# Value projections moved ahead of the attention, row maxima spread evenly, and a layer norm's products moved from VectorE to GpSimd

## The chip, the cores and the metric

One Trainium2 chip, all 8 cores. Each core computes one of the 8 sequences of the batch with the same program, without exchange. The time is the device time in microseconds of the slowest core; a kernel's time is the median over runs.

## The reference

For each sequence of 2048 tokens of width 1024 (16 heads of 64; a query and a key of rank 4 and one of rank 8 each; a hidden width of 3072):

```
xn = layernorm(x);  v = xn @ Wv.T
q1, k1 = xn @ Wq1.T, xn @ Wk1.T            # 4 per head
q2, k2 = xn @ Wq2.T, xn @ Wk2.T            # 8 per head
logits = (q1 . k1) * (q2 . k2) * 32**-0.5, causal
x = x + softmax(logits) @ v @ Wo.T + bo
g = layernorm(x) @ wg.T;  u = layernorm(x) @ wu.T    # int weights / 127
x = x + (silu(g) * u) @ wd.T
```

## The kernel before

Everything is held transposed (features on partitions, tokens along the row) and in four chunks of 512 tokens. The product of the two low-rank scores is made one product of rank 32 by expanding queries and keys; a 33rd row of the expanded query carries the negative row maximum, so that the scores come out ready for the exponential. Heads go in pairs, so a chunk has eight pairs; G = 8c + p counts pair p of chunk c. The program has three phases.

**Projection phase.** For each chunk: the first layer norm, the three projections (L611), and sixteen expansion steps (L624 to L628) that end in a copy on ScalarE (`exsc`) and a product on VectorE (`Q`, `K`). Between a step's matmuls stand those of the value projection (`values`, L644), for the value units in `V_FIRST`: each unit is 8 matmuls of 512 columns and one copy of ScalarE into `VO`. Chunks 0 and 1 have 8 units each (four matmuls a step), chunk 2 has 4 (two a step), chunk 3 none. Chunk 3's first eight steps also make the first eight rounds of maxima, for pairs 0 and 1.

**Attention in slots.** Chunk c's stage has 8 pairs of NK[c] = 4(c+1) slots, one per block of 128 keys: 32, 64, 96 and 128 slots. In a slot TensorE makes, in this order: the scores (`scores`, L708, with the mask L674) into one PSUM area that ScalarE must have read for the slot before (`Pt`, L902); a round of maxima (`maxima`, L660) for a later pair into another area that VectorE must have reduced for the round before (`reduce_round`, L983); the weighing of the values for the slot before (`weigh`, L727); a share of filling work; and what second round of maxima the slot has. `slot_rounds` gives pair p's slots the rounds of pair p + 2. Pair G has 4 (G // 8 + 1) rounds, so pairs 0 to 5 of a stage have one round in each slot, and pairs 6 and 7, which serve the next chunk, have one more for every NK[c]: 8 rounds in 4 slots in stage 0, 12 in 8 in stage 1, 16 in 12 in stage 2, none in stage 3. When a pair is done SyncE turns its maxima into a row by a DMA ahead of its scores.

**Filling work** (`fill_units`, sections in a fixed order, `SECTIONS`). Section 0, laid through stage 0, holds the 12 value units of `V_LATER` (L744, evicted by ScalarE at L918), with the matmuls that spread the softmax's sums (`rb`, L757) between. Section n > 0, laid through stage n (section 4 after the last slot, the tail), works for chunk n - 1: the output projection (`wo`, L768), the second layer norm's sums (`mean`, `sq`, L779), and then for chunks 1 to 3 the down-projection of the chunk before, units 5 to 7 (9 weight tiles, 72 matmuls, L802), for chunk 0 `rest` units without matmuls; then gate and up (L790) and the first down-projections. `share` spreads the units evenly over the slots, and `done_in` tells the other engines in which slot they come to a unit's result.

**The second layer norm.** ScalarE copies the mean (`mean2`, L924) and makes the reciprocal root (`rstd2`, L928, L930). GpSimd subtracts the mean from each of eight blocks into two buffers (`centre2`, L537), VectorE multiplies each with the root into `xn2` (the `apply` units, L1067). Block m's subtraction waits for the product of block m - 2. The first eight matmuls of gate 0 wait for one block each.

**GpSimd's queue.** It goes through the weight tiles in the order of their use: for tile t it waits until tile t - RING (RING = 10) is used, issues the load (L573, L575), and for some tiles writes the converted weights back (L555) for later chunks. `centre2` stands in this queue behind the load of the tile ten after the last of `wo`, the products of gate and up (`gated`, L542) behind the load of the tile ten after their up tile. What stands behind a waiting instruction there waits with it.

Of the kernel before, what the change touches and what calls it, by code (L numbers as in the profile page):

```python
# [102 lines left out]
NCH = 4  # L103
# [2 lines left out]
SLOT0 = [0, 32, 96, 192, 320]  # L106
CARRY = (4, 5, 6, 7)

V_FIRST = {0: range(8), 1: range(8), 2: range(4), 3: range(0)}
V_LATER = [(2, u) for u in range(4, 8)] + [(3, u) for u in range(8)]  # L110
N_VFIRST = 20


def a_rounds(G):

    return [(qt, rd) for qt in range(4) for rd in range(G // 8 + 1)]


def slot_rounds(c, p, i):

    G = 8 * c + p + 2
    if G >= 8 * NCH:
        return []
    r = a_rounds(G)
    lo, hi = i * len(r) // NK[c], (i + 1) * len(r) // NK[c]
    return [(G, k) for k in range(lo, hi)]

# [4 lines left out]

def base_section(n):

    if n == 0:
        return [("val", c, u, 8, 8) for (c, u) in V_LATER]
    c = n - 1
    s = []  # L140
    if c == NCH - 1:
        s += [("down", c - 1, 4, 24, 24), ("rb", c, 7, 4, 1)]
    elif c > 0:
        s += [("down", c - 1, 4, 24, 24)] + [("rest", c, k, 0, 2) for k in range(3)]
    else:
        s += [("rest", c, k, 0, 4) for k in range(12)]
    s += [("wo", c, m, 8, 8) for m in range(8)]
    s += [("mean", c, 0, 8, 8), ("sq", c, 0, 8, 8), ("rest", c, 20, 0, 4), ("rstd", c, 0, 0, 0)]
    if c > 0:
        s += [("down", c - 1, 5, 24, 24)]  # L150
        s += [("apply", c, kt, 0, 1) for kt in (0, 1, 2)]
        s += [("down", c - 1, 6, 24, 24)]
        s += [("apply", c, kt, 0, 1) for kt in (3, 4, 5)]
        s += [("down", c - 1, 7, 24, 24)]
        s += [("apply", c, kt, 0, 1) for kt in (6, 7)]
    else:
        s += [("rest", c, 21, 0, 16)]
        s += [("apply", c, kt, 0, 6) for kt in range(8)]
    for hc in range(24):
        s += [("gate", c, hc, 8, 8), ("up", c, hc, 8, 8)]  # L160
    s += [("down", c, m, 24, 24) for m in range(8) if c == NCH - 1 or m not in CARRY]
    return s


def section(n):


    base = base_section(n)
    if n == NCH:
        return base  # L170
    due = [G for G in SPREAD if SLOT0[n] <= SPREAD[G] < SLOT0[n + 1]]
    total = sum(u for (_, _, _, _, u) in base) + len(due)
    out, at = [], 0
    for g in base:
        while due and at >= (SPREAD[due[0]] - SLOT0[n]) * total / NS[n]:
            G = due.pop(0)
            out.append(("rb", G // 8, G % 8, 4, 1))
            at += 1
        out.append(g)
        at += g[4]  # L180
    return out + [("rb", G // 8, G % 8, 4, 1) for G in due]
# [16 lines left out]
RING = 10  # L198
# [14 lines left out]

def share(c, n):

    total = sum(u for (_, _, _, _, u) in SECTIONS[c])
    return total * n // NS[c]

# [21 lines left out]
def build():  # L240
# [168 lines left out]
    with nc.Block() as block:  # L409
# [99 lines left out]
        def _(e):  # L509
# [18 lines left out]
                    ks = slice(k * 512, (k + 1) * 512)  # L528
                    e.tensor_sub(xf[c % 2][:, ks], xf[c % 2][:, ks], mean1[c % 2]).then_inc(p_cen, 1)

            def centre2(c):

                e.wait_ge(ln2_mean, c + 1)
                for m in range(8):
                    if m >= 2:
                        e.wait_ge(ln2_app, 8 * c + m - 1)
                    e.tensor_sub(cen[m % 2], resid[c % 2][m], mean2).then_inc(ln2_cen, 1)  # L537

            def gated(c, m):
                wait_bank_read(e, ("gate", c, m))  # L540
# [23 lines left out]
            for t, k in enumerate(TILE_SRC):  # L564
                slot = t % RING
                if t >= RING:
                    e.wait_ge(tile_mm, t - RING + 1)
                    if t - RING in KEPT:
                        e.wait_ge(st_ring[slot], 16 * KEPT[t - RING])
                if t in STORED:  # L570

                    e.wait_ge(st_ring[STORED[t] % RING], 16 * KEPT[STORED[t]])
                    e.dma_start(out=ring[slot], in_=wscr[k // 2][:, k % 2, :]).then_inc(ld_ring[slot], 16)  # L573
                else:
                    e.dma_start(out=ring[slot], in_=weight_tile(k)).then_inc(ld_ring[slot], 16)  # L575
                if t - LAG in KEPT:
                    write_back(t - LAG)
                for c in range(NCH):

                    if t == TILE_NO["wo", c, 7, 0] + RING:  # L580
                        centre2(c)
                    for m in range(24):

                        if t == TILE_NO["up", c, m, 0] + RING:
                            gated(c, m)
# [371 lines left out]
        def _(e):  # L957
# [80 lines left out]

            def section_vec(key):
                kind, c, m = key  # L1040
                if kind in ("rest", "rstd", "up", "val"):
                    return
                fb = f_bank(key) if key in BANK_NO else None
                res = resid[c % 2]
                if kind == "rb":
                    b = (8 * c + m) % 2
                    e.wait_ge(rb_mm, 8 * c + m + 1)
                    if c > 0:
                        wait_tile(e, "wo", c - 1, 7)
                    e.tensor_mul(attn[m][0:64, :], un[b][0:64, 0:512], fb[0:64, :])  # L1050
                    e.tensor_mul(attn[m][64:128, :], un[b][64:128, 512:1024], fb[64:128, :]).then_inc(f_sem(key), 1)
                elif kind == "wo":
                    wait_tile(e, "wo", c, m)
                    e.wait_ge(ld_res[m], 16 * (c + 1))
                    e.scalar_tensor_tensor(res[m], fb, bo_sb[:, m:m + 1], res[m],
                                           ALU.add, ALU.add).then_inc(f_sem(key), 1)
                    wait_bank_read(e, key)
                    e.tensor_copy(xn2[m], res[m]).then_inc(r_cast, 1)
                elif kind == "sq":
                    e.wait_ge(st_mm, 2 * c + 2)  # L1060
                    wait_bank_read(e, ("mean", c, 0))
                    e.tensor_sub(rstd2, fb, rstd2).then_inc(f_sem(key), 1)
                elif kind == "apply":
                    if m == 0:
                        e.wait_ge(ln2_rstd, c + 1)
                    e.wait_ge(ln2_cen, 8 * c + m + 1)
                    e.tensor_mul(xn2[m], cen[m % 2], rstd2).then_inc(ln2_app, 1)  # L1067
                elif kind == "gate":
                    e.wait_ge(g_tanh, 24 * c + m + 1)
                    if m >= 2:  # L1070
                        e.wait_ge(h_mul, 24 * c + m - 1)
                    e.scalar_tensor_tensor(act_g[m % 2], th[m % 2], 1.0, fb,  # L1072
                                           ALU.add, ALU.mult).then_inc(f_sem(key), 1)
                elif kind == "down":
                    wait_tile(e, "down", c, m, 2)
                    e.tensor_add(res[m], res[m], fb).then_inc(f_sem(key), 1)  # L1076
# [41 lines left out]
```

## Time and profile before

| | |
|---|---|
| median of 3 runs | 1218.78 us (1217.73 to 1221.46) |
| the profiled execution | 1226.38 us |
| its span on the slowest core, core 7 | 1224.8 us, granted clock 0.948 |
| spans of the other cores | 1207.4 to 1220.7 us |
| TensorE busy | 1100.1 us (90%) |
| VectorE busy | 637.2 us (52%) |
| ScalarE busy | 549.1 us (45%) |
| GpSimd busy | 432.2 us (35%) |

All rows are of core 7, in microseconds from the start of its span. PE is TensorE, DVE VectorE, ACT ScalarE, POOL GpSimd. A granted clock of 1.00 is 2.4 GHz, of 0.50 1.2 GHz; a number between is the mean over the stretch. Stage 0 runs from 169.5 to 244.9 us, stage 1 to 468.4, stage 2 to 738.6, stage 3 to 1028.4, and the tail follows. The starts of stages and of pairs are those of their first exponential (L902).

### The profile page before, as it was taken

To read this page: it belongs to the slowest core of one execution; us is meant where nothing else is said; L and a number is where in the kernel's file an instruction comes from. 1 tells how busy PE (TensorE), PEld (TensorE's weight loads), DVE (VectorE), ACT (ScalarE), POOL (GpSimd) and SP (SyncE) were. 2 spreads that over 40 slices of the span, in tenths; PEclk is the share of its full clock that TensorE was granted. 3 is DMA by queue.
4 is the path that set the end of the run, shared out by engine and by line. 5 is a ranking of instruction groups with operands and counts; after the bars stand their busy time and mean duration, and the time that the engine had idled before them with its cause. 6 is when DMAs were issued, how large, how long until landed. Compare 5 with 4: busy or idle time off the path is not lost.

```text
span 1224.8 us, 20236 instructions; the slowest of 8 cores (1207.4 to 1224.8 us)
## 1 busy us (share of the span) xinstructions
PE 1100.1 (90%) x6240; PEld 439.5 (36%) x6240; DVE 637.2 (52%) x821; ACT 549.1 (45%) x732; POOL 432.2 (35%) x567
## 2 busy tenths in 40 slices
PE   2888789798999889999999888999999999989998
PEld 0333224333344333433333333333333333434443
DVE  2555656677444555765555656766666401521111
ACT  3465445354444422645555434645555552223200
POOL 1434400014455432245554421242333331465630
PEclk9899869887999998999999999999999999999888
DMA  8420421142888686759777753432222434254442
GB/s 215 118 69 1 70 47 43 27 69 41 138 133 133 118 134 158 135 114 183 140 152 144 188 149 87 89 107 77 71 79 78 148 100 125 86 183 135 138 146 87
DMA packets 70918, 136.51 MB, mean 111 GB/s; under 512 B 23264, under 2 KB 23392, under 8 KB 70560
## 3 DMA queue, kind: packets, MB, share of 16 engines
q0 software_dynamic: 41232, 107.77, 41.1%
q1 hardware_dynamic: 29584, 27.45, 7.8%
q8 instruction: 56, 0.92, 0.3%
q14 instruction: 46, 0.38, 0.1%
HBM read 142.32 MB, written 29.36 MB: 140 GB/s over the span
## 4 chain that ended last, share of the span: by engine, by line
PE 75%; DVE 10%; issue 6%; ACT 4%; DMA 4%; SPq 0%; DVEq 0%; POOL 0%; ACTq 0%; POOLq 0%
PE ps L790 27%; PE ps L802 12%; PE ps L727 11%; PE ps L708 6%; PE ps L660 5%; DVE mpart L983 4%; PE ps L768 4%; PE ps L611 2%; PE ps L744 1%; PE ps L644 1%; DMA xf<-xT 1%; DVE xn L974 1%; ACT Pt L902 1%; PE ps L674 1%; PE ps L779 1%
## 5 line engine op out<-in xcount | busy, mean ns | idle before, releaser
L983 DVE TENSOR_REDUCE mpart<-ps 128x2 f32<-128x1024 f32 (+2 forms) x320 | 340.7, 1065 | 233.7 <-PE ps L660 151.5
L902 ACT ACTIVATE Pt<-ps 128x1024 bf16<-128x1024 f32 (+1 forms) x320 | 286.2, 894 | 293.8 <-PE ps L708 174.6
L790 PE MATMUL ps<-xn,ring 128*128 128x512 bf16 x1536 | 376.5, 388 | 24.9 <-DVE actg L1072 15.4
L790 PEld LDWEIGHTS ps<-xn,ring 128*128 128x128 bf16 x1536 | 148.7, 99 | 216.3 <-issue 71.0
L573 POOL DMA_DIRECT2D ring<-wscr x187 | 102.8, 550 | 278.4 <-PE ps L790 138.4
L802 PE MATMUL ps<-h,ring 128*128 128x512 bf16 x768 | 191.4, 398 | 1.7 <-DVE resid L1076 1.6
L727 PE MATMUL ps<-Pt,VO 128*128 128x512 bf16 (+3 forms) x640 | 178.4, 362 | 0.0
L660 PE MATMUL ps<-K,Q 33*128 33x512 bf16 (+3 forms) x640 | 117.0, 359 | 34.3 <-DVE mpart L983 33.5
L1072 DVE SCALAR_TENSOR_TENSOR actg<-th,ps 128x512 f32<-128x512 f32 x96 | 65.8, 686 | 133.9 <-ACT th L940 133.2
L708 PE MATMUL ps<-Q,K 33*128 33x512 bf16 (+3 forms) x640 | 117.6, 363 | 9.1 <-ACT Pt L902 6.8
L542 POOL TENSOR_TENSOR h<-actg,cen 128x512 bf16<-128x512 f32 x96 | 122.7, 1278 | 3.7 <-ACT cen L937 2.2
L802 PEld LDWEIGHTS ps<-h,ring 128*128 128x128 bf16 x768 | 76.7, 101 | 97.8 <-issue 38.2
L937 ACT ACTIVATE cen<-ps 128x512 f32<-128x512 f32 x96 | 57.4, 598 | 82.6 <-PE ps L790 82.3
L940 ACT ACTIVATE th<-ps 128x512 f32<-128x512 f32 x96 | 57.4, 598 | 74.8 <-PE ps L790 74.4
L708 PEld LDWEIGHTS ps<-Q,K 33*128 33x128 bf16 x640 | 31.8, 93 | 136.6 <-issue 136.6
L575 POOL DMA_DIRECT2D ring<-wgT x40 | 22.9, 573 | 145.4 <-PE ps L768 114.1
L1076 DVE TENSOR_TENSOR resid<-resid,ps 128x512 f32<-128x512 f32 x32 | 22.0, 686 | 88.0 <-PE ps L802 87.9
L727 PEld LDWEIGHTS ps<-Pt,VO 128*128 128x128 bf16 x640 | 39.7, 99 | 75.5 <-issue 63.7
L768 PE MATMUL ps<-attn,ring 128*128 128x512 bf16 x256 | 63.2, 392 | 0.4 <-issue 0.2
L537 POOL TENSOR_TENSOR cen<-resid,mean 128x512 f32<-128x512 f32 x32 | 41.4, 1302 | 57.1 <-DVE xn L1067 45.9
L674 PE MATMUL ps<-maskrhs_sb,masklhs_sb 64*128 64x64 bf16 x1024 | 59.4, 194 | 0.0
L660 PEld LDWEIGHTS ps<-K,Q 33*128 33x128 bf16 x640 | 34.1, 95 | 63.0 <-issue 62.7
(77 smaller groups left out, 892.2 us busy)
## 6 DMA issues: line engine op xcount, KB each, us to landing
ring<-wscr POOLq DMA_DIRECT2D x187, 256.0 KB, 3.1
wscr<-ring POOLq DMA_DIRECT2D x80, 256.0 KB, 5.4
ring<-wgT POOLq DMA_DIRECT2D x40, 256.0 KB, 5.3
ring<-wuT POOLq DMA_DIRECT2D x40, 256.0 KB, 5.4
ring<-wdT POOLq DMA_DIRECT2D x40, 256.0 KB, 5.2
xf<-xT SPq DMA_DIRECT2D x8, 1024.0 KB, 11.2
resid<-xT SPq DMA_DIRECT2D x32, 256.0 KB, 7.2
out<-resid SPq DMA_DIRECT2D x32, 256.0 KB, 3.5
```

The costliest lines, as they stand in the source:

```text
L542: e.tensor_mul(h[m], act_g[m % 2], cen[m % 2]).then_inc(h_mul, 1)
L573: e.dma_start(out=ring[slot], in_=wscr[k // 2][:, k % 2, :]).then_inc(ld_ring[slot], 16)
L660: mm = e.matmul(to[:, hh * 512:hh * 512 + wd], Q33[c][p][p0:p0 + 33, qt * 128:(qt + 1) * 128], K33[p][p0:p0 + 33, rd * 512:rd * 512 + wd], ...
L674: mm = e.matmul(to[:, c0:c0 + 64], masklhs_sb[r, m0:m0 + 128], maskrhs_sb[r, kind * 64:kind * 64 + 64], start=False, stop=(half == 1))
L708: mm = e.matmul(S_PS[:, hh * 512 + off:(hh + 1) * 512], K33[p][p0:p0 + 33, i * 128:(i + 1) * 128], Q33[c][p][p0:p0 + 33, off:512], start=T ...
L727: mm = e.matmul(PV[:, hh * 512 + off:(hh + 1) * 512], VO[:, v0:v0 + 128], Pt[n % 2][:, hh * 512 + off:(hh + 1) * 512], start=(i == 0), sto ...
L768: mm = e.matmul(fb, ring[t % RING][:, k * 128:(k + 1) * 128], attn[k], start=(k == 0), stop=(k == 7))
L790: mm = e.matmul(fb, ring[t % RING][:, k * 128:(k + 1) * 128], xn2[k], start=(k == 0), stop=(k == 7))
L802: mm = e.matmul(fb, ring[t % RING][:, k * 128:(k + 1) * 128], h[8 * j + k], start=(j == 0 and k == 0), stop=(j == 2 and k == 7))
L902: e.activation(Pt[n % 2].rearrange("p (a t) -> p a t", a=2)[:, :, off:512], S_PS.rearrange("p (a t) -> p a t", a=2)[:, :, off:512], AF.Exp ...
L983: e.reduce_max(mpart[G % 2].rearrange("p (a x) -> p a x", a=2)[:, :, qt * 4 + rd:qt * 4 + rd + 1], frm.rearrange("p (a t) -> p a t", a=2)[ ...
L1072: e.scalar_tensor_tensor(act_g[m % 2], th[m % 2], 1.0, fb, ALU.add, ALU.mult).then_inc(f_sem(key), 1)
```

## The change

Three things. (a) Eight value units go from section 0 into the projection phase: chunk 2 now has all 8 there and chunk 3 has 4; the last 4 units of chunk 3 stay in section 0, in the second half of stage 0, two matmuls a slot (`SHARE0`, `section0`). (b) `slot_rounds` spreads a stage's rounds of maxima evenly over its slots (40 over 32, 72 over 64, 104 over 96); in stage 3 they lie in the first six pairs, one a slot, as before. (c) The products of the second layer norm go to GpSimd, each right behind its subtraction (`norm2`), and for chunks 1 to 3 block m stands m tiles later in GpSimd's queue than block 0; for chunk 0 all eight stand together.

```diff
@@ -106,9 +106,9 @@
 SLOT0 = [0, 32, 96, 192, 320]
 CARRY = (4, 5, 6, 7)
 
-V_FIRST = {0: range(8), 1: range(8), 2: range(4), 3: range(0)}
-V_LATER = [(2, u) for u in range(4, 8)] + [(3, u) for u in range(8)]
-N_VFIRST = 20
+V_FIRST = {0: range(8), 1: range(8), 2: range(8), 3: range(4)}
+V_LATER = [(3, u) for u in range(4, 8)]
+N_VFIRST = 28
 
 
 def a_rounds(G):
@@ -116,14 +116,19 @@
     return [(qt, rd) for qt in range(4) for rd in range(G // 8 + 1)]
 
 
+
+
+STAGE_ROUNDS = [[(G, k) for G in range(8 * c + 2, min(8 * c + 10, 8 * NCH)) for k in range(len(a_rounds(G)))]
+                for c in range(NCH)]
+
+
 def slot_rounds(c, p, i):
 
-    G = 8 * c + p + 2
-    if G >= 8 * NCH:
-        return []
-    r = a_rounds(G)
-    lo, hi = i * len(r) // NK[c], (i + 1) * len(r) // NK[c]
-    return [(G, k) for k in range(lo, hi)]
+    r, s = STAGE_ROUNDS[c], p * NK[c] + i
+    if c == NCH - 1:
+
+        return r[s * len(r) // (6 * NK[c]):(s + 1) * len(r) // (6 * NK[c])]
+    return r[s * len(r) // NS[c]:(s + 1) * len(r) // NS[c]]
 
 
 
@@ -134,8 +139,6 @@
 
 def base_section(n):
 
-    if n == 0:
-        return [("val", c, u, 8, 8) for (c, u) in V_LATER]
     c = n - 1
     s = []
     if c == NCH - 1:
@@ -162,9 +165,25 @@
     return s
 
 
+
+
+SHARE0 = [0]
+for _n in range(NS[0]):
+    SHARE0.append(SHARE0[-1] + (1 if _n >= 8 and _n % 4 == 0 else 0) + (2 if _n >= NS[0] - 4 * len(V_LATER) else 0))
+
+
+def section0():
+    s = [("rb", 0, m, 4, 1) for m in range(6)]
+    for k, (c, u) in enumerate(reversed(V_LATER)):
+        s.insert(6 - k, ("val", c, u, 8, 8))
+    return s
+
+
 def section(n):
 
 
+    if n == 0:
+        return section0()
     base = base_section(n)
     if n == NCH:
         return base
@@ -213,6 +232,8 @@
 
 def share(c, n):
 
+    if c == 0:
+        return SHARE0[n]
     total = sum(u for (_, _, _, _, u) in SECTIONS[c])
     return total * n // NS[c]
 
@@ -528,13 +549,17 @@
                     ks = slice(k * 512, (k + 1) * 512)
                     e.tensor_sub(xf[c % 2][:, ks], xf[c % 2][:, ks], mean1[c % 2]).then_inc(p_cen, 1)
 
-            def centre2(c):
-
-                e.wait_ge(ln2_mean, c + 1)
-                for m in range(8):
-                    if m >= 2:
-                        e.wait_ge(ln2_app, 8 * c + m - 1)
-                    e.tensor_sub(cen[m % 2], resid[c % 2][m], mean2).then_inc(ln2_cen, 1)
+            def norm2(c, m):
+
+                if m == 0:
+                    e.wait_ge(ln2_mean, c + 1)
+                if m >= 2:
+                    e.wait_ge(ln2_app, 8 * c + m - 1)
+                e.tensor_sub(cen[m % 2], resid[c % 2][m], mean2).then_inc(ln2_cen, 1)
+                if m == 0:
+                    e.wait_ge(ln2_rstd, c + 1)
+                e.wait_ge(ln2_cen, 8 * c + m + 1)
+                e.tensor_mul(xn2[m], cen[m % 2], rstd2).then_inc(ln2_app, 1)
 
             def gated(c, m):
                 wait_bank_read(e, ("gate", c, m))
@@ -577,8 +602,9 @@
                     write_back(t - LAG)
                 for c in range(NCH):
 
-                    if t == TILE_NO["wo", c, 7, 0] + RING:
-                        centre2(c)
+                    for m in range(8):
+                        if t == TILE_NO["wo", c, 7, 0] + RING + (m if c > 0 else 0):
+                            norm2(c, m)
                     for m in range(24):
 
                         if t == TILE_NO["up", c, m, 0] + RING:
@@ -1038,7 +1064,7 @@
 
             def section_vec(key):
                 kind, c, m = key
-                if kind in ("rest", "rstd", "up", "val"):
+                if kind in ("rest", "rstd", "apply", "up", "val"):
                     return
                 fb = f_bank(key) if key in BANK_NO else None
                 res = resid[c % 2]
@@ -1060,11 +1086,6 @@
                     e.wait_ge(st_mm, 2 * c + 2)
                     wait_bank_read(e, ("mean", c, 0))
                     e.tensor_sub(rstd2, fb, rstd2).then_inc(f_sem(key), 1)
-                elif kind == "apply":
-                    if m == 0:
-                        e.wait_ge(ln2_rstd, c + 1)
-                    e.wait_ge(ln2_cen, 8 * c + m + 1)
-                    e.tensor_mul(xn2[m], cen[m % 2], rstd2).then_inc(ln2_app, 1)
                 elif kind == "gate":
                     e.wait_ge(g_tanh, 24 * c + m + 1)
                     if m >= 2:
```

## Rows read from the trace of the kernel before

**Rows 1.** Stretches of core 7: length, busy us of each engine, clock, DMA.
```profile
80.60:106.50 25.90, 21.68 (x96) 8.62 (x95) 19.53 (x25) 19.72 (x30) 15.79 (x10) 1.00 0.00 1
...
115.20:137.90 22.70, 16.08 (x66) 5.17 (x64) 18.38 (x25) 14.13 (x24) 12.47 (x11) 1.00 0.01 2
...
144.10:169.40 25.30, 19.18 (x92) 5.15 (x92) 17.82 (x26) 10.27 (x16) 2.60 (x5) 0.60 0.60 103
...
169.50:178.80 9.30, 8.83 (x62) 3.56 (x60) 3.30 (x4) 3.41 (x5) 0.00 (x0) 0.63 0.12 30
178.90:216.00 37.10, 34.39 (x358) 17.26 (x358) 24.64 (x42) 22.39 (x33) 0.00 (x0) 1.00 0.19 42
216.10:244.90 28.80, 20.28 (x156) 8.82 (x154) 19.96 (x28) 9.30 (x14) 0.00 (x0) 0.82 0.09 22
...
1028.50:1224.80 196.30, 184.27 (x760) 76.81 (x758) 45.28 (x66) 39.81 (x63) 86.44 (x115) 0.90 0.42 130
```

**Rows 2.** TensorE in order of time, in the tail: start us, us.
```profile
1056.48 15.70 PE L802 MATMUL ps<-h,ring 128*128 128x512 bf16 x72
...
1074.88 0.38 PE L790 MATMUL ps<-xn,ring 128*128 128x512 bf16 x1 [0.23 <-DVE xn L1067]
1078.55 10.43 PE L790 MATMUL ps<-xn,ring 128*128 128x512 bf16 x40 [3.29 <-DMA ring<-wscr]
```

**Rows 3.** ScalarE in order of time, stage 0, second pair of heads.
```profile
178.88 1.02 ACT L902 ACTIVATE Pt<-ps 128x1024 bf16<-128x1024 f32 x1 [1.27 <-PE ps L674]
179.80 1.02 ACT L911 ACTIVATE un<-ps 128x1024 f32<-128x1024 f32 x1
...
183.98 0.38 ACT L902 ACTIVATE Pt<-ps 128x256 bf16<-128x256 f32 x1 [0.93 <-PE ps L674]
```

**Rows 4.** VectorE in order of time, stage 0, seventh pair of heads.
```profile
218.58 0.43 DVE L983 TENSOR_REDUCE mpart<-ps 128x2 f32<-128x256 f32 x1 [0.54 <-PE ps L674]
219.65 1.23 DVE L983 TENSOR_REDUCE mpart<-ps 128x2 f32<-128x1024 f32 x1 [0.65 <-PE ps L660]
...
228.81 0.43 DVE L1035 CAST dexp<-dinv 128x512 bf16<-128x512 f32 x1 [0.17 <-DVE dinv L1031]
```

**Rows 5.** TensorE's waits, stage 0's last two pairs: us, times, longest.
```profile
PE ps L660 <- DVE mpart L983: 8.0, 12, 1.5
```

**Rows 6.** TensorE's waits, stage 1's last two pairs.
```profile
PE ps L660 <- DVE mpart L983: 5.7, 7, 1.3
```

**Rows 7.** TensorE's waits, stage 2's last two pairs.
```profile
PE ps L660 <- DVE mpart L983: 5.9, 7, 1.3
```

**Rows 8.** Groups by line: busy us, mean ns, idle before.
```profile
L542 POOL TENSOR_TENSOR h<-actg,cen 128x512 bf16<-128x512 f32 x96 | 122.7, 1278 | 3.7 <-ACT cen L937 2.2
...
L1067 DVE TENSOR_TENSOR xn<-cen,rstd 128x512 bf16<-128x512 f32 x32 | 27.8, 884 | 3.5 <-POOL cen L537 3.3
```

**Rows 9.** Instructions on the tile cen in the tail: ns min/median/max.
```profile
L537 POOL TENSOR_TENSOR cen<-resid,mean x8: 1258/1266/1582, 1055.7 to 1072.3; 128x512 f32<-128x512 f32 x8
L1067 DVE TENSOR_TENSOR xn<-cen,rstd x8: 679/825/1670, 1062.5 to 1074.1; 128x512 bf16<-128x512 f32 x8
```

**Rows 10.** GpSimd in order of time, in the tail.
```profile
1055.74 2.48 POOL L537 TENSOR_TENSOR cen<-resid,mean 128x512 f32<-128x512 f32 x2 [1.69 <-ACT mean L924]
...
1073.53 5.32 POOL L573 DMA_DIRECT2D ring<-wscr  x10
```

**Rows 11.** ScalarE in order of time, in the tail.
```profile
1059.70 0.72 ACT L930 ACTIVATE rstd<-rstd,cells_sb 128x512 f32<-128x512 f32 x1
```

**Rows 12.** ScalarE in order of time, stage 1.
```profile
282.91 0.72 ACT L930 ACTIVATE rstd<-rstd,cells_sb 128x512 f32<-128x512 f32 x1
```

**Rows 13.** TensorE in order of time, gate 0 of chunks 0 and 1.
```profile
299.07 2.94 PE L790 MATMUL ps<-xn,ring 128*128 128x512 bf16 x11
...
541.39 0.59 PE L790 MATMUL ps<-xn,ring 128*128 128x512 bf16 x2
```

**Rows 14.** GpSimd in order of time, stage 2.
```profile
517.73 1.27 POOL L537 TENSOR_TENSOR cen<-resid,mean 128x512 f32<-128x512 f32 x1 [4.91 <-DVE xn L1067]
```

## Prediction

> **What bounds the kernel now.** I read the page first (engine shares and slices), then the stretches, then TensorE's waits, then single instructions around each place that the diff touches. TensorE is busy for 90% of the span, but it does not set the pace everywhere. The stretches [rows 1] show three regimes. In the expansion of the projection phase (first three rows) TensorE shares the pace with VectorE and ScalarE. In stage 0 (169.5 to 244.9 us) the engines run a chain: a slot's scores wait until the slot before is exponentiated, and a round of maxima waits until VectorE has reduced the round before, both in TensorE's one program order. In the tail (last row) there is no attention left and TensorE is busy for 184.27 of 196.30 us, so what stops it there is paid in full. The profiled core's span is 1224.8 us and the execution's own time 1226.4 us. The sum is made in that execution's microseconds and its difference is put on the median of 1218.8 us. The execution lies 0.6% above the median, which on a difference of some 12 us is under 0.1 us.
>
> **Values in the projection phase.** Eight value units, 64 matmuls of 512 columns, leave stage 0. Four go into chunk 2's expansion and four into chunk 3's. One matmul takes 0.216 us in a dense stretch: 72 in 15.70 us, the last shown with 0.38 us [rows 2]. Chunk 2 gets the load that chunk 1 has now, four value matmuls a step instead of two. Chunk 1's sixteen steps take 25.90 us and chunk 2's 22.70 us [rows 1], so **+3.2 us**. Bounds: 0 (hidden) and +6.9 (32 x 0.216, not hidden at all).
> Chunk 3 takes 25.30 us at a granted clock of 0.60 [rows 1]: beside VectorE's eight rounds of maxima TensorE has little to do and stands mostly at the lower of its two levels, 1.2 GHz. With two more value matmuls in each step it does per step what it does in chunk 2 now, where the clock is 1.00. I expect the clock to stay up, VectorE to set the steps as before, and the last value's eviction to show: **+0.5 us**. Bounds: -2 (the upper level also shortens the last steps) and +7 (the clock falls all the same: 32 matmuls at half speed are 13.8 us, of which about half finds room in TensorE's idle time, 6.1 of 25.3 us).
>
> **Stage 0.** The first pair of heads takes 9.3 us at clock 0.63, the next five 37.1 us (7.4 each, 1.85 a slot), the last two 28.8 us (3.6 a slot, clock 0.82) [rows 1]. What leaves is 13.8 us of TensorE's time, but TensorE is not the limit there. ScalarE's exponentials of the four widths take 0.38 to 1.02 us, the copy of the weighed values that follows a pair's first one holds it 0.9 us more, and ahead of the narrowest ScalarE is idle for 0.93 us until its scores are there [rows 3]. A round needs its matmuls, 0.54 to 0.65 us in which VectorE is idle, and then a reduction of 0.43 to 1.23 us [rows 4]. Taking the longer chain in each of four slots (1.0 us of exponential and 0.9 of copy; three quarters of 1.02 and some 0.6 of waiting, 1.4; a reduction of 0.96, between the two shown, and 0.65; one of 1.23 and 0.65) makes 6.8 us, against the 7.4 measured. So the values lie almost wholly in the chain's shadow. Taking them out of five pairs gives 0.3 us each, -1.5 us; the first pair gains 2 us if the clock enters it high.
> The evened maxima move rounds and do not make them fewer. Forty rounds in 32 slots leave eight slots with two rounds, as before; they only stand apart instead of together. A slot with two costs 3.6 - 1.85 = 1.75 us extra, because its second round waits out the first's reduction and the next slot's first round waits out the second's; TensorE's waits on the reductions in the last two pairs are 8.0 us in 12 waits [rows 5]. Between two single slots the same serial chain is there: 2 x (0.65 + 0.83) = 3.0 us against 1.6 where the rounds are narrow. I take 1.55 for 1.75, -1.6 us in all.
> Against this, slots 0 to 15 lose their fill. TensorE's own work there is 0.6 us in a slot of 1.65 (mean width 320 columns, at 0.216 us for 512: 0.13 for the scores' two halves side by side, 0.13 for the maxima, 0.27 for two weighings, the rest masks), no more than in the last two pairs now, where the clock is 0.82 on the mean [rows 1]. At the lower level a slot gets 0.2 to 0.3 us longer; for eight of them at the lower level that is +2.1 us. Stage 0 in sum: -1.5 - 2.0 - 1.6 + 2.1 = **-3.0 us**. Bounds: -13.8 (all of the removed TensorE time) and +3 (the lower level through the whole first half).
>
> **Stages 1 and 2.** Each has eight slots with two rounds before and after. In their last two pairs TensorE waits 5.7 us in 7 waits and 5.9 us in 7 waits for reductions [rows 6, 7]. A wait belongs to a double slot and the double slots stay: **0**. Bounds: -11.6 (all these waits gone) and +2. Stage 3 keeps its rounds where they were.
>
> **The products of the second layer norm.** Each of 32 goes from VectorE (884 ns on the mean, L1067) to GpSimd, where a two-input product of the same shape and types takes 1278 ns (L542) [rows 8]. VectorE is not the bound; GpSimd's queue is what matters, since now one engine does in series what two did overlapped. Per block m: a subtraction of 1.26 us (median [rows 9]), the passing of its own result, for which I take the 0.17 us that VectorE needs between two dependent instructions [rows 4] less rounding, 0.15, and a product of 1.28 us: 2.69 us. For chunks 1 to 3 one ring load is issued between blocks, 0.53 us [rows 10]: 3.23 us.
> *Tail, chunk 3.* The root is done at 1059.70 + 0.72 = 1060.4 us [rows 11]; the first product ends at 1061.8 (0.15 and 1.28 later), its subtraction having run from 1055.74 [rows 10]. Seven blocks of 3.23 us follow: 1084.4. TensorE's cover is the 72 matmuls of down-projection, over at 1072.0 us; then it takes the gate's first matmuls one per finished block. Before, its last product was there at 1074.9, and the up tile's load, held behind GpSimd's blocks, let the next matmul start at 1078.55 [rows 2]. That load is now issued right after block 0, so this wait of 3.3 us goes; what is late instead is block 7, and the first matmul of the up tile starts at 1084.8: **+6.3 us**. Queued behind blocks 1 to 7 on GpSimd are the loads of the following tiles; when block 7 ends, seven are landed or on their way and TensorE takes 1.73 us for one, so none is late. TensorE is nearly idle for 12 us instead of 6, and I add **+0.7 us** for a longer stay at the lower level after it. Bounds: +5 (6.3 less 8 x 0.15) and +11.
> The upper bound is from the same stretch: subtractions took up to 1582 ns against a median of 1266, and VectorE's products up to 1670 against 679 at best [rows 9]; where the two ran together both stretched. If each of the 14 GpSimd operations of blocks 1 to 7 still took 0.3 us more, the step would be 6.3 + 4.2 = +10.5 us. I take no stretch, as the VectorE instruction that ran beside them is the one that leaves.
> The Trainium skill (GPSIMD Engine Reference, Key points) says that GpSimd shares its SBUF interfaces with VectorE and that they contend with VectorE instructions that have two SBUF inputs. By that rule the stretch goes with L1067, and the step is +6.3 us; without it, +10.5 us.
> *Chunk 0.* All eight blocks come in a row. The root is done at 282.91 + 0.72 = 283.6 us [rows 12]; first product 285.1, seven times 2.69, the last at 303.9. TensorE made gate 0's last four matmuls from 299.07 on, ending by 300.1 [rows 13]. They will end at 304.1: **+4.0 us**. VectorE, rid of the products, lets TensorE arrive earlier, but it then waits longer, in its one order, with the attention slots behind it. Bounds 0 and +6.
> *Chunks 1 and 2.* The first product of chunk 1 ended at 517.6 (the third subtraction starts on it [rows 14]); at 3.23 us a block and a write-back's issue of the load's length for some of them, 3.55 us, block 7 ends near 543. Gate 0 starts at 541.4 with two matmuls [rows 13], and its last six come after the next slot's scores. It just fits; chunk 2 has more slots per tile. VectorE's relief is worth some tenths. **0**, bounds -1 and +3.
>
> **Sum.** 3.2 + 0.5 - 3.0 + 0 + 4.0 + 0 + 6.3 + 0.7 = +11.7 us; 1218.8 + 11.7 = 1230.5 us.
>
> **Rivals.** (1) *The other side: apart, the second rounds are free.* If TensorE's fill between them covers the reduction once neighbours are single, stage 0 loses its excess of 28.8 - 2 x 7.4 = 14.0 us (12.4 more than I counted) and stages 1 and 2 their 11.6: 1230.5 - 24.0 = 1206.5 us. It decides the sign once about half of these 24 us come. Against it: the wait needs only one double slot, and stage 0's fill, which would cover it, shrinks. 1 in 10. (2) *Stage 0 is bound by TensorE after all* and pays the whole 13.8 us: 1230.5 - 10.8 = 1219.7 us, no change. For it: TensorE busy 34.39 of 37.1 us there [rows 1]; against: that figure counts overlapping records, and the chain alone makes 6.8 of 7.4 us. 12 in 100. (3) *The clock falls* in chunk 3's expansion (+6.5) and through stage 0's first half (+6): 1243 us. For it, the 0.60 and 0.63 of these places. 15 in 100. That GpSimd's queue does not delay the tail would need 7 blocks in 10.2 us, 1.46 a block, less than two of its instructions: excluded.
>
> **Range and chances.** The forecast holds 63 in 100; its own range is 1222 to 1238 us. The range of 1216 to 1241 us takes in rival 2 and the near half of rival 3, and leaves out rival 1 and the far half of rival 3, with the thin ends of the forecast about 2 in 10. Differences under 0.3% (3.7 us) are what a measurement of this kernel can't tell from none. Faster by more: rival 1 nearly whole and an edge of rival 2, 0.10. Within: most of rival 2 and an edge of the forecast, 0.13. Slower: 0.77.
>
> **What the changed profile would show.** Chunk 2's expansion at 26 us; chunk 3's at about 25.5 with the clock near 1 (if not: rival 3). Stage 0 at 72 to 73 us with TensorE's waits on reductions spread over all pairs, not gone (gone: rival 1). Stages 1 and 2: as many such waits as before. GpSimd alternating subtraction and product without idle time in chunks 0 and 3, gate 0's last matmul waiting for GpSimd at 20 us after the root in chunk 0 and 24 us in chunk 3, and no ring load waited for after it. The prediction fails if stage 0 shrinks by over 10 us or if the tail from the root to the up tile's first matmul (18.1 us now) stays under 21 us.

## The result and the profile after

The changed kernel takes 1228.64 us (median of 4 runs, 1226.38 to 1231.57); beside it the kernel before took 1219.4 us. The ratio is 1.0073, interval 1.0054 to 1.0092: **slower by 0.7%, about 9 us**. The forecast was 1230.5 us, +11.7. In some executions of every kernel here the cores of one die run at a lower granted clock and take some per cent longer; every ratio is taken from the other executions.

To see where the 9 us are, the span is cut at the same events in both traces and the lengths are taken as the median over the eight cores, which keeps a single core's start or clock out of it. The cuts are the first expansion matmul and the next chunk's projection (expansions), the first exponential of a stage (stage 3 ends with its last one), and in the tail the end of the reciprocal root and the up tile's first matmul.

| stretch, us | before | after | difference | forecast |
|---|---|---|---|---|
| chunk 2's expansion | 22.7 | 23.8 | +1.1 | +3.2 |
| chunk 3's expansion to the first exponential | 25.2 | 23.6 | -1.6 | +0.5 |
| stage 0 | 75.9 | 73.3 | -2.6 | -3.0 |
| stage 1 | 223.1 | 231.2 | +8.1 | +4.0 |
| stage 2 | 268.5 | 270.9 | +2.4 | 0 |
| stage 3 | 288.5 | 283.4 | -5.1 | 0 |
| tail, root to the up tile's first matmul | 18.6 | 24.6 | +6.0 | +7.0 |

The differences add to +8.3 us; the rest is in the start, where the first loads of x land some us apart from run to run, and in other parts of the tail. The table shows at once what the single number hides: the forecast came out near because it missed a gain of 5 us in stage 3 and losses of 4 and 2 us in stages 1 and 2.

Two readings of the kernel before need care. Six of the kernels below (e3, e5, e6, e10, e11, e12) leave stage 0 as it was, and their medians there are 76.8 to 77.3 us, not 75.9, with TensorE 24 to 26 us at 1.2 GHz in it and not 19; so stage 0 of the changed kernel is 2.6 to 4 us shorter. And core 7, whose rows stand ahead of the prediction, ran its last 85.6 us at a granted clock of 0.81, as core 6 did its last 82, and cores 4 and 5 some 70 us ahead of stage 0:

```profile
1138.80:1224.40 85.60, 82.67 (x316) 33.94 (x313) 11.01 (x16) 9.55 (x16) 27.80 (x39) 0.81 0.40 122
```

So 0.90 in the last row of [rows 1] is not a mixture of 1.00 and 0.50 alone, and its 196.3 us must not be set beside the same length below. From stage 3's last exponential to the end, cores 0 to 3 took 183 to 186 us before, and the changed kernel takes 190 to 193 on its eight cores.

The stretches of the changed kernel's slowest core, core 1, in the columns of [rows 1] (length, busy us of TensorE, weight loads, VectorE, ScalarE, GpSimd, granted clock, DMA): chunk 2's and 3's expansions, stage 0 in its first pair, its next five and its last two, and the tail.

```profile
117.20:141.00 23.80, 21.58 (x98) 8.92 (x96) 17.39 (x25) 16.28 (x28) 12.65 (x11) 1.00 0.00 1
147.10:170.70 23.60, 19.01 (x124) 7.45 (x124) 17.74 (x26) 12.40 (x20) 2.25 (x5) 1.00 0.64 111
170.80:178.80 8.00, 5.32 (x54) 2.57 (x55) 3.90 (x6) 2.76 (x5) 0.00 (x0) 0.64 0.09 31
178.80:225.50 46.70, 38.84 (x330) 18.65 (x330) 30.03 (x48) 20.26 (x27) 0.00 (x0) 0.62 0.14 34
225.50:243.90 18.40, 14.28 (x124) 6.51 (x124) 14.04 (x19) 8.88 (x12) 0.00 (x0) 0.91 0.13 32
1028.50:1224.80 196.30, 178.00 (x801) 75.85 (x798) 37.46 (x58) 41.61 (x66) 97.37 (x125) 0.96 0.43 134
```

Chunk 3's expansion now runs at clock 1.00 instead of 0.60 [rows 1]: with 124 matmul records instead of 92 in it, TensorE is on its upper level, 2.4 GHz, throughout. The low stretch has moved into stage 0, whose first six pairs show 0.64 and 0.62 where five of them had 1.00. The first four of these pairs have lost all their value matmuls; the next value matmul comes at 207.3 us, and TensorE is at 1.2 GHz without a break until 210.5:

```profile
173.00:210.50 37.50, 31.25 (x263) 15.14 (x264) 23.36 (x38) 15.44 (x21) 0.00 (x0) 0.50 0.11 26
```

The last two pairs are 18.4 us instead of 28.8, the five in the middle 46.7 instead of 37.1.

TensorE's waits in stage 0, beside [rows 5] (us in total, times, longest):

```profile
PE ps L686 <- DVE mpart L1009: 12.3, 18, 1.5
PE ps L734 <- ACT Pt L928: 2.0, 4, 1.1
```

and in stage 1:

```profile
PE ps L686 <- DVE mpart L1009: 9.7, 11, 1.8
PE ps L816 <- POOL xn L562: 5.0, 3, 2.2
```

In stage 0 they are 12.3 us in 18 waits over all pairs, not gone. In stage 1 the maxima cost 9.7 us in 11 waits (before: 10.6 in 14), and a new line stands below: TensorE waits 5.0 us for GpSimd's products.

GpSimd in the tail, beside [rows 10]:

```profile
1066.14 1.27 POOL L562 TENSOR_TENSOR xn<-cen,rstd 128x512 bf16<-128x512 f32 x1 [3.63 <-ACT rstd L956]
1067.35 0.58 POOL L598 DMA_DIRECT2D ring<-wscr  x1
1067.95 1.28 POOL L558 TENSOR_TENSOR cen<-resid,mean 128x512 f32<-128x512 f32 x1
1069.37 1.26 POOL L562 TENSOR_TENSOR xn<-cen,rstd 128x512 bf16<-128x512 f32 x1
...
1088.74 1.26 POOL L562 TENSOR_TENSOR xn<-cen,rstd 128x512 bf16<-128x512 f32 x1
```

A block is 3.23 us from load to load (1067.35 to 1070.58, the next block's load): load 0.60, subtraction 1.28, 0.14 between an instruction and the one that waits for its result, product 1.26, which the next load's start overlaps by 0.05. Block 7 ends at 1090.0. TensorE beside [rows 2]:

```profile
1061.99 15.70 PE L828 MATMUL ps<-h,ring 128*128 128x512 bf16 x72
...
1086.92 0.59 PE L816 MATMUL ps<-xn,ring 128*128 128x512 bf16 x1 [2.64 <-POOL xn L562]
1090.15 10.10 PE L816 MATMUL ps<-xn,ring 128*128 128x512 bf16 x35 [2.64 <-POOL xn L562]
```

The 72 matmuls of the down-projection are over at 1077.7, and the last of gate 0 waits for block 7 until 1090.15; it is the first of 35 in a row, so the ring load that held the up tile before is no longer waited for. The same in chunk 0, beside [rows 13]:

```profile
304.36 0.38 PE L816 MATMUL ps<-xn,ring 128*128 128x512 bf16 x1 [2.25 <-POOL xn L562]
306.99 3.57 PE L816 MATMUL ps<-xn,ring 128*128 128x512 bf16 x8 [2.25 <-POOL xn L562]
```

Gate 0's last matmul starts at 306.99, 20.0 us after the root. The instructions on `cen` in the tail, beside [rows 9] (ns min/median/max):

```profile
L558 POOL TENSOR_TENSOR cen<-resid,mean x8: 1257/1274/1278, 1061.2 to 1087.3; 128x512 f32<-128x512 f32 x8
L562 POOL TENSOR_TENSOR xn<-cen,rstd x8: 1261/1262/1268, 1066.1 to 1088.7; 128x512 bf16<-128x512 f32 x8
```

None of these operations stretches any more: 1278 ns at most, where subtractions had reached 1582.

### The profile page after: what moved, and what is told of

Its sections match the earlier page's. It is cut to its first block, busy times and chain, and to the rows that moved or that the text cites. A ratio compares the mean times of both kernels' runs of the same rounds, so it can differ in the third digit from the quotient of the medians.

```text
span 1224.8 us, 20236 instructions; the slowest of 8 cores (1216.5 to 1224.8 us)
## 1 busy us (share of the span) xinstructions
PE 1090.2 (89%) x6240; PEld 440.7 (36%) x6240; DVE 613.2 (50%) x789; ACT 553.1 (45%) x732; POOL 472.2 (39%) x599
## 4 chain that ended last, share of the span: by engine, by line
PE 74%; DVE 10%; issue 6%; ACT 4%; DMA 3%; POOL 2%; SPq 0%; DVEq 0%; ACTq 0%; POOLq 0%
PE ps L816 27%; PE ps L828 12%; PE ps L753 10%; PE ps L734 7%; PE ps L686 5%; DVE mpart L1009 5%; PE ps L794 3%; PE ps L670 2%; PE ps L637 2%; DMA xf<-xT 1%; ACT Pt L928 1%; POOL cen L558 1%; PE ps L700 1%; PE ps L805 1%; DVE xn L1000 1%
## 5 line engine op out<-in xcount | busy, mean ns | idle before, releaser
L828 PE MATMUL ps<-h,ring 128*128 128x512 bf16 x768 | 181.8, 383 | 1.9 <-DVE resid L1097 1.6
L753 PE MATMUL ps<-Pt,VO 128*128 128x512 bf16 (+3 forms) x640 | 181.5, 367 | 0.0
L670 PE MATMUL ps<-wv,xn 128*128 128x512 bf16 x224 | 58.7, 379 | 0.0
L700 PEld LDWEIGHTS ps<-maskrhs_sb,masklhs_sb 64*128 64x128 bf16 x1024 | 51.3, 102 | 20.2 <-issue 4.3
```

The lines of the kernel that those rows point to most:

```text
L670: mm = e.matmul(bank(2 + u % 2), xn[c % 2][:, k * 512 + t * 128:k * 512 + (t + 1) * 128], wv_sb[half][:, k * 512:(k + 1) * 512], start=(k ...
L700: mm = e.matmul(to[:, c0:c0 + 64], masklhs_sb[r, m0:m0 + 128], maskrhs_sb[r, kind * 64:kind * 64 + 64], start=False, stop=(half == 1))
L753: mm = e.matmul(PV[:, hh * 512 + off:(hh + 1) * 512], VO[:, v0:v0 + 128], Pt[n % 2][:, hh * 512 + off:(hh + 1) * 512], start=(i == 0), sto ...
L828: mm = e.matmul(fb, ring[t % RING][:, k * 128:(k + 1) * 128], h[8 * j + k], start=(j == 0 and k == 0), stop=(j == 2 and k == 7))
```

## The experiments

Twelve kernels, each timed in five rounds against the kernel before on the same chip. First the three parts alone.

**e1: the values alone.** `V_FIRST`, `V_LATER`, `share` and `section0` as in the changed kernel, `slot_rounds` and the layer norm as before.

> Part (a) alone: the eight value units moved, maxima and layer norm as before. Theory 1 (stage 0 is bound by the chain through scores, exponentials and reductions): chunk 2's expansion +1.1 us, chunk 3's -1.6 us as in the changed kernel, stage 0 within 2 us of its 75.9 us with TensorE at the lower level in most of its first six pairs; whole kernel -2 to +1 us. Theory 2 (stage 0 is bound by TensorE's time): stage 0 loses near 13.8 us, whole kernel -10 us or more.

Ratio 0.9997 (0.9984 to 1.0010), no change. The expansions are 23.8 and 23.6 us as in the changed kernel, but stage 0 is 78.8 us, 3 us longer than before (1.5 to 2 us longer than in the six kernels with the same stage 0) although TensorE has 13.8 us less to do in it. So TensorE's time does not bound it, theory 2 is out; theory 1 had the direction but not the price of the lower level. Stage 0 of this kernel (slowest core):

```profile
169.20:247.80 78.60, 62.93 (x503) 28.63 (x508) 48.33 (x73) 31.44 (x44) 0.00 (x0) 0.62 0.12 31
```

The clock is 0.62 over the whole stage.

**e2: the maxima alone.** Only `slot_rounds` and `STAGE_ROUNDS`.

> Part (b) alone: the maxima spread evenly, all else as before. Theory 1 (a slot with two rounds costs the same wherever it stands): stages 0, 1 and 2 each within 2 us of before (75.9, 223.1, 268.5), whole kernel -2 to +2 us, TensorE's waits on the reductions spread over all pairs. Theory 2 (standing apart makes the second rounds cheap): stage 0 -6 us or more and the kernel faster by 8 us or more. Theory 3 (a double slot between a stage's busier slots costs more than at its end): stage 1 +4 us, which would be part of the 8 us by which the changed kernel's stage 1 is longer.

1.0015 (1.0003 to 1.0028): a small loss, under the 0.3% that counts as a difference here. Stage 0 is 73.8 us (-2.1), stage 1 223.3 (+0.2), stage 2 271.8 (+3.3), stage 3 290.4 (+1.9). Theory 2 is out. Theory 1 holds for stage 1, is missed by a tenth of a us in stage 0, and does not hold for stage 2. Theory 3's extra cost of stage 1 isn't there. Stage 2's loss stands in its second and third pairs (31.4 and 37.4 us for 28.5 and 33.6) and in the three after them (4 us in all), while its last two fall from 37 to 34 us each. Stage 3, whose rounds the edit leaves in place, is longer too; no run says why.

**e3: the layer norm alone.** `norm2` for all chunks, the products gone from VectorE.

> Part (c) alone: the second layer norm's products on GpSimd for all chunks, values and maxima as before. Theory 1: chunk 0 from the root to gate 0's last matmul 16.5 to 20 us (+3.5), tail from the root to the up tile's first matmul 19 to 24.6 us (+5.5), stage 3 -5 us because GpSimd's ring loads no longer come in one burst that delays the small transfers of the softmax's sums; whole kernel +4 to +7 us. Theory 2 (stage 3's gain came from parts a or b): stage 3 stays at 288.5 us and the whole kernel is +9 to +12 us.

1.0072 (1.0057 to 1.0087), as much as the whole change. Chunk 0 from root to gate 0's last matmul 20.2 us, tail 24.6 us, stage 1 229.0, stage 3 283.5: theory 1 in each place. The whole, +8.8 us, is above its 4 to 7: stage 1 is 6 us longer where 3.5 were expected, and stage 2 is 2 us longer.

**e5: the layer norm for chunks 1 and 2 only.** `ON_GPSIMD = (1, 2)`; VectorE keeps its products for the other chunks.

```diff
-                    if t == TILE_NO["wo", c, 7, 0] + RING:
+                    if c not in ON_GPSIMD and t == TILE_NO["wo", c, 7, 0] + RING:
                         centre2(c)
+                    for m in range(8):
+                        if c in ON_GPSIMD and t == TILE_NO["wo", c, 7, 0] + RING + (m if c > 0 else 0):
+                            norm2(c, m)
```

> Part (c) for chunks 1 and 2 only; chunks 0 and 3 keep subtraction on GpSimd and product on VectorE, values and maxima as before. Theory 1: stage 3 -5 us, stage 2 0 to +2 us, chunk 0 and the tail as before; whole kernel -3 to -5 us, faster than the kernel before. Theory 2 (the stage 3 gain is of another part): within 2 us of before.

0.9960 (0.9945 to 0.9976), **faster by 0.4%**. Stage 3 is 283.7 us, stage 2 268.9. Next the two ends by themselves, with the same edit for other chunks.

**e6: for chunk 3 only.**

> Products on GpSimd for chunk 3 (the tail) only, all else as before. Theory (GpSimd's serial blocks outlast TensorE's 72 matmuls): tail from the root to the up tile's first matmul 24.6 us against 17.3 to 19.7 in the kernels with VectorE's products, stages 0 to 3 as before; whole kernel +5 to +7 us. Rival (part of part (c)'s cost is elsewhere): under +3 us.

1.0054 (1.0039 to 1.0070), +6.6 us; root to up tile 24.6 us on every core, against medians of 17.5 to 18.9 us in the kernels whose last products VectorE makes.

**e11: for chunk 0 only.**

> Products on GpSimd for chunk 0 only, all else as before. Theory: from the root to gate 0's last matmul 20 us against 16.5 (+3.5), and a longer stay at the lower clock level makes stage 1 longer by 5 to 6 us in all, as in the run with part (c) alone (229.0 against 223.1); whole kernel +4.5 to +6 us. Rival (only the wait counts, the clock does not): stage 1 +3.5 us.

1.0057 (1.0036 to 1.0078), +6.9 us, a little above the 4.5 to 6 expected. Root to gate 20.2 us against 16.2, +4, as forecast; stage 1 228.9 us against 222.5 to 223.1. The two us beyond the wait go with a longer stay at the lower level in stage 1 (28.0 us against 23.9). The three pieces add up: -4.0, +5.4 and +5.7 thousandths make +7.1, the whole part made +7.2.

Why does moving the products of chunks 1 and 2 gain? The edit does two things: it frees VectorE, and it breaks up what GpSimd's queue holds back. Two kernels take these apart.

**e10: spread, but on VectorE.** For chunks 1 and 2 (`SPREAD_SUBS`) GpSimd's subtraction m stands m tiles later; the products stay where they were.

```diff
-                    if t == TILE_NO["wo", c, 7, 0] + RING:
+                    if c not in SPREAD_SUBS and t == TILE_NO["wo", c, 7, 0] + RING:
                         centre2(c)
+                    for m in range(8):
+                        if c in SPREAD_SUBS and t == TILE_NO["wo", c, 7, 0] + RING + m:
+                            sub2(c, m)
```

> The kernel before with one edit: for chunks 1 and 2 GpSimd's subtraction of block m stands m tiles later in its queue, as in the changed kernel, but the products stay on VectorE. Theory 1 (the gain of parts (c) in stage 3 comes from the ring loads, no longer held back and let go in one burst that delays the transfer of the softmax's sums): stage 3 near 284 us, root to up tile in chunk 2 36 us, whole kernel -3 to -5 us like the run with products of chunks 1 and 2 on GpSimd. Theory 2 (the gain comes from VectorE, freed of the products): stage 3 stays near 288.5 us, whole kernel within 1.5 us of before.

0.9997 (0.9984 to 1.0011). Neither theory alone: stage 3 gains 3.5 us (285.0), and stage 2 loses 3.6 (272.1), all of it in its second pair (32.2 us for 28.5). In stage 2 VectorE, in its own order, now stands waiting for a subtraction that GpSimd makes later (slowest core, 500 to 560 us):

```profile
DVE xn L1079 <- POOL cen L546: 4.9, 3, 2.8
```

**e12: on GpSimd, but in one block.** As e5, all eight blocks ahead of the next ring load.

> Products of chunks 1 and 2 on GpSimd, but all eight blocks in one piece in its queue, ahead of the next ring loads. Theory 1 (spread loads matter): GpSimd's queue is held for about 21 us after the root and nine loads go out together, so part or all of the gain in stage 3 is lost, stage 3 at 286 to 289 us. Theory 2 (VectorE's relief matters): stage 3 near 284 us, kernel -4 us as with the spread blocks.

1.0005 (0.9992 to 1.0018). Stage 2 is 269.0 us, stage 3 287.5: four fifths of the gain in stage 3 are lost. VectorE's longest wait on a transfer there (slowest core, 800 to 860 us):

```profile
DVE dinv L1047 <- DMA dcol<-un: 5.2, 1, 5.2
```

So the gain in stage 3 is that of the loads' order in GpSimd's queue; moving the products is what lets the queue be spread without VectorE paying for it. The trace of before shows the mechanism. GpSimd in stage 3, around the end of chunk 2's layer norm:

```profile
812.72 1.26 POOL L537 TENSOR_TENSOR cen<-resid,mean 128x512 f32<-128x512 f32 x1 [0.84 <-DVE xn L1067]
813.92 0.56 POOL L573 DMA_DIRECT2D ring<-wscr  x1
814.48 0.55 POOL L555 DMA_DIRECT2D wscr<-ring  x1
815.02 1.06 POOL L573 DMA_DIRECT2D ring<-wscr  x2
816.07 0.54 POOL L555 DMA_DIRECT2D wscr<-ring  x1
816.61 1.59 POOL L573 DMA_DIRECT2D ring<-wscr  x3
```

Six ring loads and two write-backs of 256 KB go out in 4.3 us, as soon as the last subtraction is made. In the middle of them SyncE issues the transfers of the softmax's sums, 2 KB each:

```profile
817.04 0.55 SPq L460 DMA_DIRECT2D dcol<-un  x1
817.63 1.05 SPq L461 DMA_DIRECT2D dcol<-un  x1
```

Such transfers take 3.2 us in the median of the page; these are waited for by VectorE until 825.9 us, and through it by TensorE until 826.8:

```profile
DVE dinv L1031 <- DMA dcol<-un: 4.0, 1, 4.0
```

```profile
826.80 0.60 PE L757 MATMUL ps<-ident_sb,dexp 128*128 128x128 bf16 x4 [2.18 <-DVE dexp L1035]
```

In the changed kernel the loads go out one per block:

```profile
817.37 0.58 POOL L598 DMA_DIRECT2D ring<-wscr  x1 [0.18 <-POOL xn L562]
817.98 1.28 POOL L558 TENSOR_TENSOR cen<-resid,mean 128x512 f32<-128x512 f32 x1
819.40 1.26 POOL L562 TENSOR_TENSOR xn<-cen,rstd 128x512 bf16<-128x512 f32 x1
820.61 0.58 POOL L598 DMA_DIRECT2D ring<-wscr  x1
```

and this wait isn't there.

The whole difference in stage 3 stands in this one pair, the third. Its length (median of the eight cores), VectorE's wait on this transfer and TensorE's time at 1.2 GHz within the pair (range over the eight cores):

| kernel | third pair, us | wait, us | at 1.2 GHz, us |
|---|---|---|---|
| before | 41.5 | 4.0 to 6.5 | 3.4 to 6.8 |
| e12 | 40.7 | 2.7 to 6.4 | 0 to 6.8 |
| e10 | 38.1 | none | none |
| e5 | 36.9 | none | none |
| changed | 36.5 | none | none |

So the late transfer costs twice: TensorE stands idle for it, and then, on every core of the kernel before, runs at the lower level for at least 3.4 us.

**e8: the changed kernel with chunks 0 and 3 back on VectorE.**

> The changed kernel but with the products of chunks 0 and 3 back on VectorE. Theory (costs of part (c) lie in chunk 0 and in the tail and add to the rest): 3.5 us less at chunk 0 and 5 to 6.5 us less in the tail than the changed kernel, so about 9 to 11 us below it and -1 to +2 us against the kernel before. Rival (the costs come from the products' being on GpSimd at all): within 3 us of the changed kernel.

0.9984 (0.9975 to 0.9993), about 11 us below the changed kernel: the two ends are its loss. It is also 3 us above e5, which lacks parts (a) and (b): in this form these two together cost time.

**e9: stage 0's clock.** The changed kernel with matmuls whose result nobody reads, while bank 1 of the fill is free.

```diff
+                        if c == 0 and s < 12:
+                            for _ in range(3):
+                                e.matmul(F_PS[1], xn[1][:, 0:128], wv_sb[1][:, 0:512], start=True, stop=True)
```

> The changed kernel with three matmuls of 512 columns added in each of stage 0's first twelve slots, whose results are thrown away: work that only keeps TensorE occupied. Theory 1 (the chain sets the pace and the lower level costs): the granted clock in slots 0 to 12 is back near 1.00, and stage 0 is shorter than the changed kernel's 73.3 us by 2 to 4 us although TensorE does 7.8 us more. Theory 2 (the clock is irrelevant, the chain is all): stage 0 the same within 1 us. Theory 3 (TensorE bound): stage 0 longer by 4 us or more.

Stage 0 71.7 us against 73.3, and stage 1 229.1 against 231.2, with TensorE at the lower level for 13.7 us of stage 0 instead of 44.4. The whole: 1.0060 (1.0045 to 1.0074) against 1.0073, intervals that overlap. Stage 0 of its slowest core:

```profile
171.60:243.30 71.70, 56.49 (x545) 27.85 (x544) 48.11 (x73) 31.95 (x44) 0.00 (x0) 0.90 0.13 34
```

Work added to TensorE made the stage shorter, if by 1.6 us and not the 2 to 4 expected: the lower level costs something there, but much less than the 31 us by which it was cut. The cores of the kernel before fit this in their stage 0: the four with 17.1 us at the lower level take 75.4 to 75.5 us, the three with 25.0 to 25.9 us take 77.1 to 77.4.

**e13 and e14: what pays, together.** Values moved, layer norm on GpSimd for chunks 1 and 2, the added matmuls of e9; e13 with the maxima spread in stage 0 only, e14 with the maxima as before.

> The parts that paid, together: values moved, maxima spread evenly in stage 0 only, products on GpSimd for chunks 1 and 2 only, and three thrown-away matmuls in each of stage 0's first twelve slots. If the effects add: expansion -0.5 us, stage 0 about 72 us against 75.9 (-4), stages 1 and 2 as before, stage 3 -4.8, tail as before: whole kernel -8 to -10 us, ratio 0.992 to 0.994. If the gain of the norm part and of stage 0 do not add: no better than the 0.996 of chunks 1 and 2 alone.

> As the run beside it, but with the maxima as before. Values moved and maxima crowded in the last two pairs: the values alone made stage 0 78.8 us with the clock low for 59 us; if the clock was the reason, stage 0 is now 71 to 74 us and the kernel within 2 us of the one beside it; if the crowded maxima are, stage 0 stays above 76 us.

e13: 1208.74 us, ratio **0.9926** (0.9912 to 0.9940), the fastest kernel here, 9 us below the kernel before and 1.5% below the changed one by the ratios. e14: 0.9945 (0.9927 to 0.9963). Their stage 0, slowest core of each, e13 then e14:

```profile
168.40:240.70 72.30, 57.58 (x544) 27.81 (x544) 48.11 (x73) 31.94 (x44) 0.00 (x0) 0.88 0.13 34
```

```profile
169.50:247.30 77.80, 64.04 (x544) 29.34 (x544) 48.38 (x73) 31.11 (x44) 0.00 (x0) 0.77 0.12 31
```

Medians 71.9 and 76.9 us: with the values gone, spreading the maxima is worth 5 us in stage 0, and e14's expectation that the clock alone explains e1's long stage fell. About 2 us of it are given back in stage 1 (223.6 us against 221.8), and the whole kernels differ by 2.3 us with intervals that overlap. The clock is lower too where the maxima are crowded, 0.77 against 0.88 in the same stage.

## Why the prediction was right, and where it was not

**Chunk 2's expansion: mis-sized.** +1.1 us for +3.2. The sixteen steps do not go at chunk 1's pace. Chunk 1's also hold the squares of chunk 3 on ScalarE, 3.8 us, and chunk 2's have none left to make (ScalarE is busy 19.72 us in chunk 1's expansion [rows 1] and 16.28 in chunk 2's after). VectorE's eight products of the first layer norm are shorter as well, 6.7 us in all beside 8.9 in chunk 1's expansion. Which of the two sets the pace is read from rows and wasn't tried.

**Chunk 3's expansion: the clock stayed up as forecast,** and the gain of the upper level, which I had only as a bound (-2), was nearly the value: -1.6 us for +0.5. Rival 3's first half is out.

**Stage 0: right in sum (-2.6 for -3.0), its terms not.** The chain bounds it and not TensorE's time, as e1 shows and rival 2 denied. But in "I take 1.55 for 1.75, -1.6 us in all" the gain was too small: spreading gave -2.1 us alone (e2) and -5.0 beside the moved values (e14 to e13). And the other three terms, -1.5, -2.0 and +2.1, which belong to the moved values, add to -1.4 us where e1 was 1.5 to 3 us longer: the lower level cost more, or the freed chain gave less, than I took. That the two errors met near -3.0 is luck.

**Stages 1 and 2, maxima: 0 forecast, +0.2 and +3.3 measured (e2),** the second beyond my bound of +2. The double slots stay, so rival 1 (their waits vanish) is out. Why they cost more in stage 2 when they stand apart is open: TensorE's waits on reductions are 10.9 us there in e2 against 9.1, which is half of it (core 1 of each), and no run separates the rest.

**Chunk 0: the wait right, what follows it missed.** +4 us at the gate (e3, e11) as forecast; stage 1 as a whole is 6 us longer in e11, the clock's part of which I had counted only in the tail.

**Chunks 1 and 2: the step that failed.** "VectorE's relief is worth some tenths. 0, bounds -1 and +3." I saw that GpSimd's queue holds the loads behind the layer norm and asked only whether a load would then come too late. I did not ask what the held loads do when they are let go: they went out in one burst and delayed a 2 KB transfer that TensorE's order depends on. Breaking the burst is worth 3.5 to 5 us in stage 3 (e10, e5, four fifths lost again in e12). It lay in no term and no bound of mine.

**The tail: right.** A block takes 3.23 us as worked out, the gate waits for the last one, the ring load is no longer waited for. Root to up tile 24.6 us against the 18.1 of the profiled core, +6.5 for +6.3; against the median core's 18.6 it is +6.0, and e6, which does this alone, is +6.6 us for my 7.0.

**No stretch of GpSimd's operations.** The Trainium skill (GPSIMD Engine Reference, Key points) says that GpSimd contends for its SBUF interfaces with VectorE instructions that have two SBUF inputs. By that rule the stretch goes with L1067, and the trace of the tail agrees: with L1067 gone the longest operation is 1278 ns. Had they stretched by the 0.3 us each of my bound, the tail would have been some 4 us longer.

The direction was understood: two terms carried it, the two places where GpSimd's serial blocks have too little cover. That the sum was near (+11.7 for +9) is in part luck, because an unseen gain of 5 us and unseen losses of 4 to 6 us stood against each other.

## What to carry to other kernels

Before moving work between engines, compare each place with its cover: the same move cost nothing where 8 blocks of 3.2 us lay beside 27 us or more of other work (the 0.4% gained there came from the order of the loads), and it lost 0.5 and 0.6% at the two places where they lay beside 12 us (the tail) and 16 us (chunk 0, with blocks of 2.6 us). A queue that issues transfers and also computes has a second cost besides lateness: what it holds back comes out at once, and small transfers that others wait for can land late beside it. And look at a stretch's granted clock before taking work out of it: fill can be what keeps it up, and evening out one kind of work can be worth more once the other is gone, as in stage 0 (5 us instead of 2).

## What the hardware showed that was not expected

Of transfers of 2 KB, which land in 3.2 us in the median, two that were issued between 817.0 and 818.7 us had both landed only at 825.9 us, 7 to 9 us later, when six loads and two write-backs of 256 KB were issued in the 4.3 us around them; all eight cores show this wait, 4.0 to 6.5 us long, and none does where the loads go out one by one. And 36 matmuls that nobody reads, 7.8 us of TensorE at full speed, made the stage in which they stand 1.6 us shorter, the granted clock in it being 0.90 instead of 0.70 over the stage.
